# Cross attention on one core: 64-row score products in pairs, and a new order of TensorE's step

## The chip, the cores and the metric

The kernel runs on one core of a Trainium2 chip. The metric is the device time of one execution in microseconds (us).

## The reference, cut to what matters

A block of 16 samples; each has 256 rows of x (128 channels) and 64 rows of context. 16 heads of 8 channels, a padding mask over the keys, softmax, projection, residual, and an MLP of 512 hidden channels with exact GELU. All in float32.

```python
xq = layer_norm(x, qn_w, qn_b);  ctx = layer_norm(context, cn_w, cn_b)
q = (xq @ q_w).reshape(B, N, H, D);  kv = (ctx @ kv_w).reshape(B, M, 2, H, D)
attn = jnp.einsum('bnhd,bmhd->bhnm', q, k) * scale
attn = jax.nn.softmax(jnp.where(xa_mask[:, None], neg, attn), axis=-1)
x = x + jnp.einsum('bnhm,bmhd->bnhd', attn, v).reshape(B, N, C) @ proj_w + proj_b
x = x + gelu(layer_norm(x, n2_w, n2_b) @ fc1_w + fc1_b) @ fc2_w + fc2_b
```

## The kernel before, in words

All engines are programmed by hand with semaphores; each has its own stream, and the order in a stream is the order of the code. There are B = 16 samples, N = 256 queries, M = 64 keys, G = 4 groups of HG = 4 heads, R = HG x D = 32 rows of one group.

*Precision by slots.* q and k are split into a high part (what the fp32r format of TensorE's fast products holds) and a low part. The 128 rows of `qs` and `ks` are four slots of 32 rows (a slot row is a channel of one group); q slots 0 and 1 hold the high part, 2 and 3 the low one, and for k slots 0 and 2 hold high and 1 and 3 low, so that one product over 128 rows sums all four partial products. `slot_rows(s)` (L288) says which partitions form a slot: slot 0 is partitions 0 to 31, slot s over 0 is every third partition from 31 + s. `key_slot` and `slots` on SyncE (SP) copy khl and qhl into the slots by DMA.

*Block-diagonal keys.* `k_slots` (L397) on GpSimd (POOL) makes `kbd`: for each group the keys of its 4 heads side by side (4 x 64 columns), each zero outside the rows of its head, by a product with the selector `hsel`. `k_for_max` (L389) makes `km` in the same way from slot 0 of ks alone, on 32 rows. `prepare_v` makes `vbd` from the values.

*One sample.* Scores are computed twice. `scores_for_max` (L1060) multiplies qm (32 rows of q, the mask and more) with km, 8 matmuls per sample; VectorE reduces each of four banks (`maxima`, L845), `max_transposed` transposes the maxima and ScalarE copies them back into qm (`mct_copied`), from where they enter the second scores. `scores(b, k, turn)` (L1082) makes the transposed scores of group k: two halves a of 2 heads (128 columns of kbd) against 256 queries, each a product of kbd and qs over 128 rows and a product of rsel and qm that adds maxima and mask, into `t_bank[k % 2]`. ScalarE's `exps(b, k, par)` (L627) makes the exponentials of one bank into `pt`; a score call waits for the exponentials that used its bank last. `numerator` and `denominator` (L1107 on) multiply pt with vbd and vsel in tiles of 128 rows x 32 columns of the array (`weighted`, `tile_position=(0, R * q)`), both into the bank `od`; ScalarE's `inverse` and VectorE's `quotient` make the quotient, `project` multiplies with proj_w, VectorE adds the residual.

*Order.* `steps` (L234) calls each engine's `step(i, turn)` for i = 0 to 14: the samples are staggered, so that step i has the scores of sample i, the maxima of i + 1 transposed, the products for the maxima of i + 2, q of i + 3, the numerators and denominators of i - 1 and the projection of i - 2. TensorE's step before (L1189): scores of groups 0 and 1; x transposed; maxima transposed; products for maxima 0 and 1; scores 2; products 2; project_q; scores 3; products 3; numerator, denominators; project. ScalarE's step (L636): normalise of sample i + 3, inverse of i - 2, then four exps with mct_copied and x_copied behind the first and q_high behind the second. Behind the steps stand the last sample and then the MLP in 8 chunks (`mlp`, `chunk_steps`), which the change leaves alone but for one place of `h_high(0, 0)`.

*TensorE's helper.* All products are recorded at line 1016, the body of `mm`; the tiles' names tell them apart.

## Time and profile before

| | us |
|---|---|
| median of 3 runs | 189.85 (188.59 to 190.0) |
| the profiled execution | 189.31 |
| its span | 187.5 |
| TensorE (PE) busy | 171.0 |
| weight loads (PEld) busy | 142.2 |
| VectorE (DVE) busy | 126.5 |
| ScalarE (ACT) busy | 124.1 |
| GpSimd (POOL) busy | 99.7 |

The profile is one execution. A matmul's end is modelled and its time overlaps with that of its successors, so busy times of TensorE don't add up; starts are measured. A name such as bank<-qs,kbd is output <- inputs, 128\*128 are rows and columns of the array in use, and 128x256 is the output. "[0.30 <-ACT pt L632]" behind a row is the time for which the engine stood idle before it and what ended that.

### The profile page before, as it was taken

How to read it: one execution, taken by the hardware profiler on the slowest of the kernel's cores; microseconds unless marked ns; L12 is line 12 of the kernel's file. 1: busy time of each engine (PE TensorE's matmuls, PEld its weight loads, DVE VectorE, ACT ScalarE, POOL GpSimd, SP SyncE). 2: the span in 40 equal slices, each digit the busy share in tenths (PEclk: the TensorE clock that was granted, in tenths of full speed). 3: DMA queues.
4: the chain of work that ended last, by engine and by line, in shares of the span. 5: the costliest groups of instructions: out<-in, count | busy, mean ns of one | idle time of the engine just before them, and what ended most of it. 6: DMA issues, size and time to landing. Idle time of an engine off the chain costs nothing.

```text
span 187.5 us, 4360 instructions
## 1 busy us (share of the span) xinstructions
PE 171.0 (91%) x1502; PEld 142.2 (76%) x1502; DVE 126.5 (67%) x380; ACT 124.1 (66%) x258; POOL 99.7 (53%) x83
## 2 busy tenths in 40 slices
PE   0388878899999999999999999999899999999994
PEld 0366667877887698779877877666798998899893
DVE  7996598567998677997789888378888134141111
ACT  4878958678777777887778766746897336426500
POOL 8305799399888679787977767300132202202200
PEclk9999999999999999999999999999999999999999
DMA  4966999897688677668774650000002101102103
GB/s 170 347 177 206 200 196 201 227 220 185 215 205 174 171 191 171 151 159 168 155 206 123 167 144 3 0 3 0 0 0 59 31 25 58 56 0 59 56 0 112
DMA packets 24497, 23.40 MB, mean 125 GB/s; under 512 B 2176, under 2 KB 22912, under 8 KB 24480
## 3 DMA queue, kind: packets, MB, share of 16 engines
q1 hardware_dynamic: 24432, 23.05, 48.8%
q8 instruction: 9, 0.15, 0.4%
q0 software_dynamic: 48, 0.13, 0.3%
q14 instruction: 8, 0.07, 0.1%
HBM read 4.30 MB, written 2.10 MB: 34 GB/s over the span
## 4 chain that ended last, share of the span: by engine, by line
PE 81%; ACT 6%; DVE 6%; DMA 4%; issue 2%; DVEq 0%; SPq 0%; ACTq 0%
PE bank L1016 75%; DMA qm<-qhl 2%; DMA cs<-in_ctx 2%; PE bank L1053 2%; PE bank L1079 2%; PE bank L1242 2%; DVE mc L850 1%; PE bank L1029 1%; ACT pt L632 1%; DVE stats L803 1%; ACT L695 1%; ACT pt L704 1%; DVE qhl L842 1%; ACT qhl L554 1%; DVE cn L814 1%
## 5 line engine op out<-in xcount | busy, mean ns | idle before, releaser
L850 DVE TENSOR_REDUCE mc<-bank 128x8 f32<-128x512 f32 x64 | 40.8, 682 | 2.8 <-PE bank L1016 2.7
L632 ACT ACTIVATE pt<-bank 128x512 f32<-128x512 f32 x64 | 36.6, 596 | 6.4 <-PE bank L1016 6.2
L399 POOL TENSOR_TENSOR kbd<-ks,consts 128x1024 fp32r<-128x1024 f32 x16 | 30.6, 1913 | 12.2 <-PE bank L1016 12.1
L391 POOL TENSOR_TENSOR km<-ks,consts 32x1024 fp32r<-32x1024 f32 x16 | 30.5, 1906 | 11.6 <-DMA ks<-khl 10.4
L1016 PE MATMUL bank<-qs,kbd 128*128 128x256 f32 x128 | 35.7, 307 | 0.6 <-ACT pt L632 0.3
L704 ACT ACTIVATE pt<-bank,b 128x512 f32<-128x512 f32 x32 | 21.7, 690 | 19.3 <-PE bank L1016 19.2
L486 POOL TENSOR_TENSOR cs<-x,row 128x512 f32<-128x512 f32 x8 | 10.3, 1290 | 44.6 <-DVE cn L965 31.7
L1016 PE MATMUL bank<-qm,rsel 128*128 128x256 f32 x128 | 32.2, 280 | 0.0
L1016 PEld LDWEIGHTS bank<-w,pt 128*128 128x128 f32 x256 | 29.7, 192 | 0.6
L1016 PE MATMUL bank<-w,pt 128*128 128x128 f32 x256 | 29.7, 275 | 0.0
L1016 PEld LDWEIGHTS bank<-qs,kbd 128*128 128x128 f32 x128 | 24.1, 188 | 3.8 <-issue 1.7
L1016 PE MATMUL bank<-qs,w1hl 128*128 128x512 f32 x96 | 26.4, 410 | 0.5 <-DVE qs L957 0.5
L1016 PE MATMUL bank<-km,qm 128*128 128x256 f32 x128 | 23.6, 292 | 1.2 <-issue 0.6
L1016 PEld LDWEIGHTS bank<-qm,rsel 128*128 128x128 f32 x128 | 24.2, 189 | 0.1
L1016 PEld LDWEIGHTS bank<-qs,w1hl 128*128 128x128 f32 x96 | 16.8, 189 | 4.0 <-DVE qs L957 0.7
L1016 PEld LDWEIGHTS bank<-km,qm 128*128 128x128 f32 x128 | 18.0, 189 | 2.0 <-issue 1.6
L965 DVE TENSOR_TENSOR cn<-bank,cs 128x512 f32<-128x512 f32 x7 | 4.8, 692 | 20.5 <-PE bank L1016 20.5
L1016 PE MATMUL bank<-pt,vbd 128*32 128x256 f32 x256 | 17.1, 385 | 0.3 <-ACT pt L632 0.3
L1016 PE MATMUL bank<-pt,consts 128*32 128x256 f32 x256 | 16.8, 379 | 0.0
L539 ACT ACTIVATE xn<-xs,shift,rstd 128x128 f32<-128x128 f32 x32 | 13.9, 493 | 0.0
L416 POOL TENSOR_TENSOR vbd<-vraw,consts 128x256 f32<-128x256 f32 x16 | 10.2, 637 | 5.3 <-PE bank L1016 5.3
L563 ACT ACTIVATE lnd<-bank 128x256 f32<-128x256 f32 x16 | 6.2, 385 | 9.6 <-PE bank L1016 8.1
(108 smaller groups left out, 268.7 us busy)
## 6 DMA issues: line engine op xcount, KB each, us to landing
qs<-qhl SPq DMA_DIRECT2D x64, 128.0 KB, 3.2
qm<-maskt SPq DMA_DIRECT2D x16, 256.0 KB, 3.7
ks<-khl SPq DMA_DIRECT2D x16, 128.0 KB, 2.7
qm<-qhl SPq DMA_DIRECT2D x16, 128.0 KB, 3.3
out<-cn SPq DMA_DIRECT2D x7, 256.0 KB, 2.2
xs<-in_x SPq DMA_DIRECT2D x2, 512.0 KB, 6.5
xs<-in_x SPq DMA_DIRECT2D x4, 256.0 KB, 3.6
w<-in_weights SPq DMA_DIRECT2D x3, 256.0 KB, 3.7
```

The lines of the kernel that those rows point to most:

```text
L391: nc.gpsimd.tensor_tensor(km[par][0:R, :, :, :], ks[0:R, :, ds(M * b, M)].bitcast(F32).unsqueeze(2).to_broadcast([R, G, HG, M]), hsel[0:R, ...
L399: nc.gpsimd.tensor_tensor(kbd[par][:, :, :, :], ks[:, :, ds(M * b, M)].bitcast(F32).unsqueeze(2).to_broadcast([P, G, HG, M]), hsel[:, :].u ...
L416: nc.gpsimd.tensor_tensor(vbd[par][:, :, :, :], vraw[:, ds(b, 1), :].rearrange("p o (q r) -> p (o q) r", q=G).unsqueeze(2) .to_broadcast([ ...
L486: nc.gpsimd.tensor_tensor(x1b[par][:, :, :], x1[:, ds(CH * j, CH), :], row[:, 1:2, :].to_broadcast([P, CH, C]), ALU.add).then_inc(x1b_done, 1)
L539: last = nc.scalar.activation(xn[par][:, t, :], xs[:, ds(TB * b + t, 1), :].squeeze(1), ACT.Identity, bias=shift[:, ds(NC + TB * b + t, 1) ...
L563: nc.scalar.activation(lnd[:, :], nd[:, N:2 * N], ACT.Ln).then_inc(ln_done, 1)
L632: nc.scalar.activation(pt[par][:, 2 * k:2 * k + 2, :], t_bank[k % 2][:, :].rearrange("p (j n) -> p j n", j=2), ACT.Exp, scale=SCALE).then_ ...
L704: nc.scalar.activation(gl[par][:, k, :], s_bank[k][:, :], ACT.Gelu, bias=b1[:, k:k + 1])\
L850: nc.vector.tensor_reduce(mc[par][:, t, RX + 8 * half:RX + 8 * half + 8], s_bank[k][:, :].rearrange("p (h m) -> p h m", m=M), AX.X, ALU.ma ...
L965: nc.vector.tensor_tensor(yo[par][:, :, :], t_bank[par][:, :].rearrange("p (t c) -> p t c", t=CH), x1b[par][:, :, :], ALU.add).then_inc(y_ ...
L1016: return nc.tensor.matmul(o, lhsT, rhs, start=start, stop=stop, **kw)
L1053: last = nc.tensor.transpose(xt_bank(b)[:, P * t:P * t + P], xn[par][:, t, :], ident[:, :])
```

## The change

What it does, in words:

- `slot_rows(s)` is every fourth partition from s, so slot row r lies on partitions 4r to 4r + 3. Heads 0 and 1 of a group then fill the lower 64 partitions, heads 2 and 3 the upper 64.
- `kbd` shrinks to 2 x 64 columns per group (selector `esel`: which of a pair of heads); the heads of a pair have 64 of the 128 rows.
- The high part of k for km has its own tile `kb` (32 partitions), filled by `key_bounds(n)`, four new DMAs of 128 KB; two of them wait for km_done.
- `scores(b, k, turn)` is called for k = 0 and 2 alone and does two groups: pair a of heads goes to bank a, by a product over 64 rows with `tile_position=(M * a, 0)`. It waits for the exponentials of both banks.
- TensorE's step: scores 0; x and maxima transposed; all four products for maxima; project_q; numerator; scores 2; denominators; project.
- ScalarE's step: `normalise` stands behind q_high and is one sample further ahead (i + 4). In the code behind the steps, `exps(B - 1, 3, 1)` stands ahead of `h_high(0, 0)`, and the two calls of scores with odd k are gone.

```diff
@@ -128,7 +129,8 @@
         xt = sb("xt", [P, N], F32)
         qhl = [sb(f"qhl{p}", [P, 2, N], F32R) for p in range(2)]
         qs = [sb(f"qs{p}", [P, G, N], F32R) for p in range(4)]
-        kbd = [sb(f"kbd{p}", [P, G, HG, M], F32R) for p in range(2)]
+        kbd = [sb(f"kbd{p}", [P, G, 2, M], F32R) for p in range(2)]
+        kb = [sb(f"kb{p}", [R, G, 4 * M], F32R) for p in range(2)]
         vbd = [sb(f"vbd{p}", [P, G, 2, R], F32) for p in range(2)]
         mc = [sb(f"mc{p}", [P, TB, P], F32) for p in range(2)]
         qm = [sb(f"qm{p}", [P, G, N], F32R) for p in range(4)]
@@ -287,7 +289,7 @@
 
             def slot_rows(s):
 
-                return slice(0, R) if s == 0 else slice(R + s - 1, P, G - 1)
+                return slice(s, P, G)
 
             def key_slot(n, part, s):
 
@@ -295,7 +297,15 @@
                 cols = slice(256 * n, 256 * n + 256)
                 sp.wait_ge((k_hi, k_split)[part], min(n, 2) + 1)
                 sp.dma_start(ks[slot_rows(s), :, cols].bitcast(F32), khl[:, part, cols].bitcast(F32))\
-                  .then_inc(ks_first if n == 0 and s == 0 else ks_loaded[n], 16)
+                  .then_inc(ks_loaded[n], 16)
+
+            def key_bounds(n):
+
+                sp.wait_ge(k_hi, min(n, 2) + 1)
+                if n >= 2:
+                    sp.wait_ge(km_done, 4 * (n - 1))
+                sp.dma_start(kb[n % 2][:, :, :].bitcast(F32), khl[:, 0, 256 * n:256 * n + 256].bitcast(F32))\
+                  .then_inc(kb_loaded[n], 16)
 
             def key_slots(n, parts=(0, 1)):
 
@@ -320,6 +330,7 @@
             sp.wait_ge(mask_ready, 1)
             for b in range(2):
                 copy_mask(sp, b, b)
+            key_bounds(0)
             key_slots(0)
             sp.dma_start(w[:, W1:W2], weights[:, W1:W2]).then_inc(ld_f, 16)
             copy_mask(sp, 2, 2)
@@ -327,6 +338,7 @@
             slots(1, 1)
             slots(2, 2)
             copy_mask(sp, 3, 3)
+            key_bounds(1)
             key_slots(1, (0,))
             slots(3, 3)
             key_slots(1, (1,))
@@ -342,6 +354,8 @@
                 if 4 <= b < 12:
                     n, part, s = 1 + b // 4, b % 4 // 2, (0, 2, 1, 3)[b % 4]
                     key_slot(n, part, s)
+                if b in (6, 10):
+                    key_bounds(2 + b // 10)
                 if b in (5, 6, 7):
                     load_x(b - 2)
                 if b == 13:
@@ -390,7 +404,7 @@
 
                 nc.gpsimd.tensor_tensor(
                     km[par][0:R, :, :, :],
-                    ks[0:R, :, ds(M * b, M)].bitcast(F32).unsqueeze(2).to_broadcast([R, G, HG, M]),
+                    kb[b // 4 % 2][:, :, M * (b % 4):M * (b % 4) + M].bitcast(F32).unsqueeze(2).to_broadcast([R, G, HG, M]),
                     hsel[0:R, :].unsqueeze(1).unsqueeze(3).to_broadcast([R, G, HG, M]), ALU.mult)\
                     .then_inc(km_done, 1)
 
@@ -398,8 +412,8 @@
 
                 nc.gpsimd.tensor_tensor(
                     kbd[par][:, :, :, :],
-                    ks[:, :, ds(M * b, M)].bitcast(F32).unsqueeze(2).to_broadcast([P, G, HG, M]),
-                    hsel[:, :].unsqueeze(1).unsqueeze(3).to_broadcast([P, G, HG, M]), ALU.mult)\
+                    ks[:, :, ds(M * b, M)].bitcast(F32).unsqueeze(2).to_broadcast([P, G, 2, M]),
+                    esel[:, :].unsqueeze(1).unsqueeze(3).to_broadcast([P, G, 2, M]), ALU.mult)\
                     .then_inc(kbd_done, 1)
 
             def prepare(b, par):
@@ -629,7 +646,8 @@
 
                     wait(act, od_mm, b - 1)
                 act.wait_ge(t_mm, 4 * b + k + 1)
-                nc.scalar.activation(pt[par][:, 2 * k:2 * k + 2, :],
+                first = 4 * (k // 2) + k % 2
+                nc.scalar.activation(pt[par][:, first:first + 3:2, :],
                                      t_bank[k % 2][:, :].rearrange("p (j n) -> p j n", j=2),
                                      ACT.Exp, scale=SCALE).then_inc(exp_done, 1)
 
@@ -648,10 +666,9 @@
                     exps(0, 3, par)
                     mct_copied(1, 1)
                     return
-                if has(i + 3):
-                    if i in (1, 5, 9):
-                        act.wait_ge(scales_ready, 2 + i // 4)
-                    normalise(i + 3, 1 - par)
+                if i == 1:
+                    act.wait_ge(scales_ready, 2)
+                    normalise(4, 0)
                 if has(i - 2):
                     inverse(i - 2)
                 for k in range(4):
@@ -663,10 +680,14 @@
                         mct_copied(i + 1, (turn + 1) % 4)
                     if k == 0 and has(i + 3):
                         x_copied(i + 3)
+                    if k == 0 and i == 1:
+                        v_copied(3)
                     if k == 1 and has(i + 3):
                         q_high(i + 3, (turn + 3) % 4)
-                    if k == 2 and i == 1:
-                        v_copied(3)
+                    if k == 1 and has(i + 4):
+                        if i in (4, 8):
+                            act.wait_ge(scales_ready, 2 + i // 4)
+                        normalise(i + 4, par)
                     if k == 3 and i in (3, 7):
                         seeds(3 + i // 7, NC + LATE[3 + i // 7], 8)
                     if k == 3 and i == B - 3:
@@ -1086,16 +1107,21 @@
                     pe.wait_ge(kbd_done, b + 1)
                     pe.wait_ge(qs_loaded[turn], copied_slots(b, turn))
                     pe.wait_ge(mct_done, b + 1)
-                if isinstance(b, int) and b == 0 and k < 2:
-
-                    pe.wait_ge(v_ready, 1 + k)
-
-                wait(pe, exp_done, 4 * b + k - 1)
-                for a in range(2):
-                    o = t_bank[k % 2][:, N * a:N * a + N]
-                    mm(o, kbd[par][:, k, 2 * a:2 * a + 2, :], qs[turn][:, k, :], True, False)
-                    last = mm(o, rsel[:, 2 * k + a, :], qm[turn][:, 0, :], False, True)
-                last.then_inc(t_mm, 1)
+                if isinstance(b, int) and b == 0 and k == 0:
+
+                    pe.wait_ge(v_ready, 2)
+
+                wait(pe, exp_done, 4 * b + k)
+                for e in range(2):
+                    for a in range(2):
+                        rows = slice(M * a, M * a + M)
+                        mm(t_bank[a][:, N * e:N * e + N], kbd[par][rows, k + e, :, :], qs[turn][rows, k + e, :],
+                           True, False, tile_position=(M * a, 0))
+                    for a in range(2):
+                        last = mm(t_bank[a][:, N * e:N * e + N], rsel[:, 2 * (k + e) + a, :], qm[turn][:, 0, :],
+                                  False, True)
+                        if e == 1:
+                            last.then_inc(t_mm, 1)
 
             def weighted(nd, par, lhs, off, a):
 
@@ -1191,9 +1215,8 @@
                 if isinstance(i, int) and i == 0:
                     first_step()
                     return
-                for k in range(2):
-                    if has(i):
-                        scores(i, k, turn)
+                if has(i):
+                    scores(i, 0, turn)
                 if isinstance(i, int) and i == 1:
                     values(2)
                 if has(i + 3):
@@ -1202,25 +1225,20 @@
                     x_transposed(i + 3, 1 - par)
                 if has(i + 1):
                     max_transposed(i + 1, 1 - par)
-                for k in range(2):
+                if isinstance(i, int) and i == 1:
+                    values(3)
+                for k in range(4):
                     if has(i + 2):
                         scores_for_max(i + 2, k, ahead)
+                if has(i + 3):
+
+                    pe.wait_ge(mct_done, i + 2)
+                    project_q(i + 3)
+                if has(i - 1):
+                    numerator(i - 1, 1 - par)
                 if has(i):
                     scores(i, 2, turn)
-                if has(i + 2):
-                    scores_for_max(i + 2, 2, ahead)
-                if has(i + 3):
-
-                    pe.wait_ge(mct_done, i + 2)
-                    project_q(i + 3)
-                if isinstance(i, int) and i == 1:
-                    values(3)
-                if has(i):
-                    scores(i, 3, turn)
-                if has(i + 2):
-                    scores_for_max(i + 2, 3, ahead)
                 if has(i - 1):
-                    numerator(i - 1, 1 - par)
                     denominator(i - 1, 1 - par, 0)
                     denominator(i - 1, 1 - par, 1)
                 if has(i + 3):
@@ -1325,15 +1341,18 @@
 
 def slot_row(p):
 
-    return p if p < R else (p - R) // (G - 1)
+    return p // G
 
 
 def constants():
 
     ident = np.eye(P, dtype=np.float32)
     hsel = np.zeros((P, HG), np.float32)
+    for p in range(R):
+        hsel[p, p // D] = 1
+    esel = np.zeros((P, 2), np.float32)
     for p in range(P):
-        hsel[p, slot_row(p) // D] = 1
+        esel[p, slot_row(p) // D % 2] = 1
     vsel = np.zeros((P, 2, R), np.float32)
     for p in range(P):
         for a in range(2):
```

## Rows read from the trace of the kernel before

**Rows 1.** The page: busy time of TensorE, share of the span, instructions; granted clock in 40 slices.
```profile
PE 171.0 (91%) x1502; PEld 142.2 (76%) x1502; DVE 126.5 (67%) x380; ACT 124.1 (66%) x258; POOL 99.7 (53%) x83
...
PEclk9999999999999999999999999999999999999999
```

**Rows 2.** The chain's shares; then two steps of the loop: us, busy (and count) of each engine, clock, DMA.
```profile
PE 81%; ACT 6%; DVE 6%; DMA 4%; issue 2%; DVEq 0%; SPq 0%; ACTq 0%
...
67.66:73.88 6.22, 6.22 (x69) 5.03 (x67) 5.08 (x14) 4.76 (x11) 5.08 (x5) 1.00 0.72 172
80.17:86.40 6.23, 6.23 (x69) 5.03 (x67) 5.42 (x17) 4.77 (x12) 5.11 (x5) 1.00 0.75 166
```

**Rows 3.** The page's groups: the products of one score call.
```profile
L1016 PE MATMUL bank<-qs,kbd 128*128 128x256 f32 x128 | 35.7, 307 | 0.6 <-ACT pt L632 0.3
...
L1016 PE MATMUL bank<-qm,rsel 128*128 128x256 f32 x128 | 32.2, 280 | 0.0
```

**Rows 4.** Timeline of TensorE in a score call: start us, us, engine, line, operation.
```profile
97.77 0.28 PE L1016 MATMUL bank<-qs,kbd 128*128 128x256 f32 x1
97.89 0.28 PE L1016 MATMUL bank<-qm,rsel 128*128 128x256 f32 x1
...
98.36 0.28 PE L1016 MATMUL bank<-qm,rsel 128*128 128x256 f32 x1
```

**Rows 5.** Timeline of TensorE: numerators with the denominators right behind them.
```profile
118.93 1.07 PE L1016 MATMUL bank<-pt,vbd 128*32 128x256 f32 x16
119.82 1.05 PE L1016 MATMUL bank<-pt,consts 128*32 128x256 f32 x16
```

**Rows 6.** The same view: numerators and denominators apart, with full products between.
```profile
122.38 1.07 PE L1016 MATMUL bank<-pt,vbd 128*32 128x256 f32 x16
123.38 0.39 PE L1016 MATMUL bank<-qs,kbd 128*128 128x256 f32 x1
123.61 0.28 PE L1016 MATMUL bank<-qm,rsel 128*128 128x256 f32 x1
...
123.84 0.28 PE L1016 MATMUL bank<-qm,rsel 128*128 128x256 f32 x1
124.05 1.07 PE L1016 MATMUL bank<-pt,consts 128*32 128x256 f32 x16
```

**Rows 7.** Timeline of TensorE: the end of a step of the loop and the next one's start.
```profile
102.37 1.05 PE L1016 MATMUL bank<-pt,consts 128*32 128x256 f32 x16
103.34 0.71 PE L1016 MATMUL bank<-w,on 128*128 128x128 f32 x4
103.81 0.37 PE L1016 MATMUL bank<-qs,kbd 128*128 128x256 f32 x1
```

**Rows 8.** Timeline of TensorE at the start: first use of kbd, and a wait.
```profile
26.20 0.28 PE L1016 MATMUL bank<-qs,kbd 128*128 128x256 f32 x1
...
31.95 0.35 PE L1016 MATMUL bank<-qs,kbd 128*128 128x256 f32 x1 [0.26 <-ACT qm L569]
```

**Rows 9.** Timeline of ScalarE: exponentials, one and two in a row.
```profile
98.26 0.60 ACT L632 ACTIVATE pt<-bank 128x512 f32<-128x512 f32 x1 [0.31 <-PE bank L1016]
...
101.17 1.08 ACT L632 ACTIVATE pt<-bank 128x512 f32<-128x512 f32 x2
```

**Rows 10.** Timeline of GpSimd: the first kbd, and one of a step with its vbd.
```profile
20.05 1.90 POOL L399 TENSOR_TENSOR kbd<-ks,consts 128x1024 fp32r<-128x1024 f32 x1
...
101.40 1.92 POOL L399 TENSOR_TENSOR kbd<-ks,consts 128x1024 fp32r<-128x1024 f32 x1 [1.04 <-PE bank L1016]
103.53 0.64 POOL L416 TENSOR_TENSOR vbd<-vraw,consts 128x256 f32<-128x256 f32 x1 [0.21 <-PE bank L1016]
```

**Rows 11.** The page: busy share of the DMA engines in 40 slices; issues of the key slots.
```profile
DMA  4966999897688677668774650000002101102103
...
ks<-khl SPq DMA_DIRECT2D x16, 128.0 KB, 2.7
```

More of the change, by code:

```diff
@@ L58 @@
 NVEC = 6 + KH
-NCONST = P + NVEC + HG + 2 * R
+NCONST = P + NVEC + HG + 2 + 2 * R
 WQ, WK, WV, WP, W1, W2 = 0, C, 2 * C, 3 * C, 4 * C, 4 * C + HID
@@ L84, in xattn_block @@
         hsel = consts[:, P + NVEC:P + NVEC + HG]
-        vsel = consts[:, P + NVEC + HG:NCONST].rearrange("p (a r) -> p a r", a=2)
+        esel = consts[:, P + NVEC + HG:P + NVEC + HG + 2]
+        vsel = consts[:, P + NVEC + HG + 2:NCONST].rearrange("p (a r) -> p a r", a=2)
         row = sb("row", [P, 2, C], F32)
@@ L183, in xattn_block @@
             sem("cn_ready"), sem("ct_tr"), sem("ct_ready"), sem("ct_twice"), sem("k_mm"), sem("k_hi"), sem("k_split"))
-        ks_loaded, ks_first = [sem(f"ks_loaded{n}") for n in range(4)], sem("ks_first")
+        ks_loaded, kb_loaded = ([sem(f"ks_loaded{n}") for n in range(4)], [sem(f"kb_loaded{n}") for n in range(4)])
         wk_ready, wv_ready, cshift_ready, cn1_ready = sem("wk_ready"), sem("wv_ready"), sem("cshift_ready"), sem("cn1_ready")
@@ L422, in _ @@
             pool.wait_ge(ld_v, 16)
-            pool.wait_ge(ks_first, 16)
+            pool.wait_ge(kb_loaded[0], 16)
             k_for_max(0, 0)
             k_for_max(1, 1)
-            pool.wait_ge(ks_loaded[0], 48)
+            pool.wait_ge(ks_loaded[0], 64)
             k_slots(0, 0)
@@ L454, in two @@
                 project_bias(first + 1)
+            pool.wait_ge(kb_loaded[1], 16)
             pool.wait_ge(ks_loaded[1], 64)
@@ L459, in _ @@
             two(4)
+            pool.wait_ge(kb_loaded[2], 16)
             pool.wait_ge(ks_loaded[2], 64)
@@ L465, in _ @@
             two(8)
+            pool.wait_ge(kb_loaded[3], 16)
             pool.wait_ge(ks_loaded[3], 64)
@@ L690, in _ @@
             exps(B - 1, 2, 1)
+            exps(B - 1, 3, 1)
             h_high(0, 0)
-            exps(B - 1, 3, 1)
             inverse(B - 2, s_bank[3])
@@ L1175, in first_step @@
                 scores(0, 0, 0)
-                scores(0, 1, 0)
                 x_transposed(3, 1)
@@ L1181, in first_step @@
                 scores(0, 2, 0)
-                scores(0, 3, 0)
                 pe.wait_ge(qlo_done, 4)
@@ L1215, in step @@
                     project_q(i + 3)
-                if isinstance(i, int) and i == 1:
-                    values(3)
-                if has(i):
-                    scores(i, 3, turn)
-                if has(i + 2):
-                    scores_for_max(i + 2, 3, ahead)
                 if has(i - 1):
                     numerator(i - 1, 1 - par)
+                if has(i):
+                    scores(i, 2, turn)
+                if has(i - 1):
                     denominator(i - 1, 1 - par, 0)
@@ L1293, in _ @@
             scores(B - 1, 0, 3)
-            scores(B - 1, 1, 3)
             pe.wait_ge(mct_done, B)
@@ L1304, in _ @@
             h_transposed(0, 0)
-            scores(B - 1, 3, 3)
             project(B - 3, 1, s_bank[2])
@@ L1346, in constants @@
                 rsel[H * part + 2 * j + e, j, M * e:M * e + M] = 1
-    return ident, hsel, vsel, rsel
+    return ident, hsel, esel, vsel, rsel
 def by_partition(rows, tiles):
@@ L1376 @@
     rows = np.broadcast_to(np.stack([a["proj_b"], a["fc2_b"]]), (P, 2, C))
-    ident, hsel, vsel, rsel = constants()
-    consts = np.concatenate([ident, vecs, hsel, vsel.reshape(P, 2 * R)], axis=1)
+    ident, hsel, esel, vsel, rsel = constants()
+    consts = np.concatenate([ident, vecs, hsel, esel, vsel.reshape(P, 2 * R)], axis=1)
     arrays = {"x": by_group(by_partition(a["x"], NT)), "ctx": by_partition(a["ctx_1024"], NC), "mask": mask, "mask_t": mask_t,
```

1 line of the change is left out of this document (removed).

## The prediction, made before the changed kernel ran

> **What bounds the kernel now.** I read the busy shares first, then the chain that ended last, then single steps of the main loop, then single instructions inside a step. TensorE is busy 91% of the span at a granted clock of 1.0 throughout (that is the 2.4 GHz level) [rows 1], and the chain lies 81% on it [rows 2]. A step of the loop (one sample's attention) takes 6.22 to 6.23 us, and TensorE is busy for all of it, while VectorE is busy 5.1 to 5.4, ScalarE 4.8 and GpSimd 5.1 [rows 2]. So a step lasts as long as TensorE's instructions need, and what is added to or taken from TensorE there shows in full; what leaves GpSimd shows as nothing. The busy numbers of a matmul can't be summed: a 256-column matmul is shown with 280 to 307 ns [rows 3], but in a run of score products six start from 97.77 to 98.36, which is 0.59 / 5 = 0.118 us apart [rows 4]. I count in starts.
>
> **The change on TensorE, part by part.** Three edits touch its stream.
>
> (a) The products with kbd. There are 8 of 128 rows per sample (128 in all [rows 3]). They become 8 of 64 rows, in 4 pairs, the two of a pair on the upper and the lower half of the array and into different banks. If the two run beside each other, one start interval of 0.118 goes per pair, less a small stagger: I take 0.11, so 4 x 0.11 = 0.44 us a sample. That tiles can run beside each other shows at the numerators: 16 instructions of 256 columns, 32 columns wide in the array, start in 119.82 - 118.93 = 0.89 us, 0.056 each [rows 5], half of 0.118. Those are tiles by columns; tiles by rows are nowhere in this trace. Bounds: 0 (they run one after the other) to 0.12 a pair.
>
> (b) The shape of the array in use. Each pair (shape 64x128) is followed by two full products with rsel (128x128), then the next pair. The trace has no change to 64x128, but it has changes between 128x128 and 128x32, and they are not free. Near the end one numerator group already stands alone between full products: it starts at 122.38, the full score product behind it at 123.38, the next at 123.61, the fourth at 123.84, and the denominators at 124.05 [rows 6]. With no change of shape, the numerators take 0.89 [rows 5] and the four products 4 x 0.118 = 0.47, so the denominators would start 1.36 after 122.38; they start 1.67 after. The excess is 0.31 us. It splits in two: leaving the narrow shape costs 1.00 - 0.89 = 0.11 before the first wide product and 0.23 - 0.118 = 0.11 before the second, whose predecessor has its weights still to load; entering costs 0.21 - 0.118 = 0.09 between 123.84 and 124.05. So: about 0.20 to go to a shape with 128-column weights (I take a little less than the 0.22 of rounded starts, so that the parts give the 0.31), and 0.11 to go to 32-column weights. The same shows at the end of an ordinary step: the sixteen denominator instructions need 0.97 to the next full product where the numerators need 0.89 to the next narrow one [rows 5, 7].
>
> Per sample, the new order goes full to half rows, back, to half rows, back (first score call), and the same again in the second call: 8 changes, all to 128-column weights. If each costs what the measured one does: 8 x 0.20 = 1.60 us. Bounds of one: 0 (the hardware treats half rows and full rows alike) to 0.22; between them, 0.10 (the array empties, but the next weights load meanwhile). I take 0.20: the nearest rows are changes of shape on the same engine with the same weight size.
>
> The Trainium skill, "TensorEngine Tiling (Array Packing)", Key Properties, says that changing the tiling mode drains TensorE, while changing only the tile doesn't, and it lists 64x128 as a mode apart from 128x128. By that rule the 8 changes are paid; its section Theoretical Speedup promises up to twice the rate for 64 rows, and by that alone the kernel would gain. The trace agrees with the first for 128x32 [rows 6] and has nothing on half rows.
>
> (c) The order. The numerators now stand alone between project_q and the second score call, and the denominators behind it, where the two were joined (steps 1 to 14). The stretch behind the numerators, into half rows, is already among the 8 of (b). New is one more entry to the narrow shape before the denominators: 0.11. The last samples have this split already [rows 6]. Moving the last two groups of products for maxima up changes no count.
>
> Sum per step: 1.60 + 0.11 - 0.44 = +1.27 us. Steps 1 to 14: 17.8. Sample 0: 1.60 - 0.44 = 1.2, of which a part lies beside waits that TensorE has there (0.26 at 31.95 [rows 8] and its like). The last sample: one of its 8 changes exists already, so 1.40 - 0.44 = 1.0. Together 20.0; I take off 0.8 for the waits at both ends, since ScalarE and VectorE set part of the time there: +19.2. The profiled execution took 189.3 us (span 187.5 and 1.8 around it); 0.5 less than the median 189.85 and within the spread of the runs shown, so I make no correction: 189.3 + 19.2 = **208.5 us**.
>
> **The rest, each at nothing in the forecast.**
> - Banks. A score call now fills both banks, and the next call waits for both exponentials (before, for the one of the same bank). The tightest place is from the second call of a step to the first of the next. The product that ends a call to the start of its exponential takes 98.26 - 97.89 = 0.37 [rows 4, 9], two exponentials 1.08 [rows 9], and I allow 0.1 for the return; the first bank is complete one product (0.12) earlier: 1.43 us. Meanwhile TensorE has the change (0.21), denominators (103.34 - 102.37 = 0.97) and project (103.81 - 103.34 = 0.47) [rows 7]: 1.65. So 0.2 us of cover; with it gone, a step would pay what is missing, and the next late thing is ScalarE's own queue. There normalise moved behind q_high, one sample earlier: 0.9 us of work before the third exponential, while TensorE still does project_q and numerators; ScalarE is busy 4.8 of 6.2 [rows 2].
> - kbd on GpSimd writes 512 instead of 1024 elements a partition: 1.92 us [rows 10] to about half; 16 times, some 15 us of GpSimd time. It waits for TensorE (1.04 us of idle before it [rows 10]), not TensorE for it: hidden, worth 0. Bounds of one: 0.64 (the 256-element vbd [rows 10]) to 1.92. At the start km and kbd come after each other (first kbd at 20.05, first use at 26.20 [rows 8, 10]), so 0 there too.
> - Four more DMAs of 128 KB (kb), in SP's queue ahead of the key slots; their like lands in 2.7 us [rows 11]. Key slots and all behind them start later by the issue of one. The first km waits for the first kb as it waited for the first slot. The first third of the span has busy DMA engines [rows 11], so I put 0 to 0.7 us on the start and take 0, as 6 us lie between kbd and its use. The other three are asked for samples ahead. The wait on km_done ahead of two of them blocks the mask and slots behind it on SP, but that km was made three samples earlier.
> - next_mask waits for a sample's last score product, now behind the numerators, some 1 us later; the mask is needed at the second next step, over 6 us on.
>
> **Rivals.**
> - *Half rows cost no change of shape.* Then the only new prices are the way from numerators into the second score call (0.20) and into the denominators (0.11), against 0.44: -0.13 a step, x 14 = -1.8, and -0.44 for each of samples 0 and 15: 189.3 - 2.7 = 186.6 us, faster. For it: no row shows half rows, and both halves have the same columns. Against: the change from 128x128 to 128x32 also keeps all cells in use and still costs. It decides by the price of the other seven changes: over 0.13 / 7 = 0.02 us each, a step loses.
> - *A change costs half (0.10), as the weights load meanwhile.* 8 x 0.10 + 0.11 - 0.44 = 0.47 a step: 6.6, and 0.6 for the ends: 196.5. For it: weight loads are preloaded in every run of equal shapes. Against: after the lone numerators the second product came late by 0.11, which is the weights not being there [rows 6].
> - *No price, but the pair doesn't overlap* (the change doesn't do what it says): +0.31 x 14 = 4.3: 193.6. For it: 128-column weight loads may be what sets the 0.118. Against: the tiles of rows 5.
> - *Full price and no overlap*: 208.5 + 64 x 0.11 = 215.5.
>
> **How the numbers follow.** Full price 0.49, half price 0.13, free changes 0.30, free without overlap 0.05, full price without overlap 0.03. The likeliest alone has 204 to 212 (0.17 to 0.22 for each of the 8 x 16 - 1 = 127 changes that are new, around 0.20: -3.8 to +2.5, and the ends). The range must reach to the free case, as 0.30 can't be left out: 186 to 212. A measurement of this kernel can tell about 1% (1.9 us) from no change. Free changes give 186.6, 1.7% under the median: most of that case (0.24) is faster by over 1%, the rest (0.06), with a wait on exponentials in it, and a little of the middle cases within 1%: 0.08. Slower 0.68.
>
> **What would show it.** Right: inside a score call two kbd matmuls start within 0.02 us, the first rsel product 0.2 to 0.3 us later, and the next pair again later than 0.118 after the second; a step takes 7.4 to 7.6 us, TensorE's weight loads show gaps put down to issue; kbd at about 1.0 us; no waits on exponentials. Wrong: steps of 6.1 us or less (changes of shape between half and full rows free), kbd starts 0.118 apart within a pair (no overlap), or a TensorE waiting for exponentials or for slots at the first score call of a step.

## The result, and the profile after

The changed kernel takes 212.22 us in the median (211.45 to 212.75, 4 runs), the kernel before 189.93; the ratio is 1.118, 95% interval 1.111 to 1.125. The profiled execution took 212.75 us with a span of 211.0, 23.5 more than before. I had forecast 208.5 and a range up to 212.0: the direction and the price of a change of shape held, but the time lies outside the range, as waits that I had put at nothing came on top.

The page of the changed kernel: busy time, the clock, kbd on GpSimd, and the weight loads of the rsel products, last with the same group of the kernel before (L1016); then two steps of the loop (us, busy and count of PE, PEld, DVE, ACT and POOL, clock, DMA share).

```profile
PE 192.4 (91%) x1502; PEld 142.2 (67%) x1502; DVE 127.2 (60%) x380; ACT 124.9 (59%) x258; POOL 87.2 (41%) x83
...
PEclk9999589999999999999999999999999999999999
...
L413 POOL TENSOR_TENSOR kbd<-ks,consts 128x512 fp32r<-128x512 f32 x16 | 16.6, 1040 | 48.8 <-PE bank L1037 48.8
...
L1037 PEld LDWEIGHTS bank<-qm,rsel 128*128 128x128 f32 x128 | 19.0, 188 | 8.2
...
L1016 PEld LDWEIGHTS bank<-qm,rsel 128*128 128x128 f32 x128 | 24.2, 189 | 0.1
```

```profile
70.86:78.69 7.83, 7.69 (x67) 4.98 (x66) 5.02 (x14) 4.89 (x13) 4.32 (x4) 1.00 0.45 131
94.43:102.26 7.83, 7.69 (x67) 4.97 (x66) 5.06 (x11) 4.87 (x13) 4.32 (x4) 1.00 0.42 118
```

TensorE does the same 1502 instructions [rows 1]. A step takes 7.83 us where it took 6.22 [rows 2], while VectorE and ScalarE do in it what they did before within 0.4 us, and GpSimd does 0.8 us less. kbd on GpSimd fell from 1.92 us [rows 10] to 1.04, and nothing came of it. The weight loads of the rsel products show the changes of shape. A half-row pair stands ahead of every second one of these loads, and the engine's idle time before the group grew from 0.1 us to 8.2: 64 times 0.13 us. The same group has 4.3 us in e1 below, with 32 such changes, 16.3 in e4 with 128, and 0.0 in e2 with none.

One step on TensorE, from the second score call to project_q of the next step (start us, us, engine, line, operation):

```profile
103.02 1.07 PE L1037 MATMUL bank<-pt,vbd 128*32 128x256 f32 x16
104.02 0.39 PE L1037 MATMUL bank<-qs,kbd 64*128 64x256 f32 x2
104.33 0.50 PE L1037 MATMUL bank<-qm,rsel 128*128 128x256 f32 x2
104.77 0.39 PE L1037 MATMUL bank<-qs,kbd 64*128 64x256 f32 x2
105.08 0.50 PE L1037 MATMUL bank<-qm,rsel 128*128 128x256 f32 x2
105.52 1.07 PE L1037 MATMUL bank<-pt,consts 128*32 128x256 f32 x16
106.52 0.71 PE L1037 MATMUL bank<-w,on 128*128 128x128 f32 x4
107.16 0.38 PE L1037 MATMUL bank<-qs,kbd 64*128 64x256 f32 x2
107.47 0.50 PE L1037 MATMUL bank<-qm,rsel 128*128 128x256 f32 x2
107.90 0.38 PE L1037 MATMUL bank<-qs,kbd 64*128 64x256 f32 x2
108.21 0.51 PE L1037 MATMUL bank<-qm,rsel 128*128 128x256 f32 x2
108.55 0.38 PE L1074 MATMUL bank<-consts,xn 128*128 128x128 f32 x2
108.77 0.38 PE L1100 MATMUL bank<-consts,mc 128*128 128x128 f32 x2
108.91 1.19 PE L1037 MATMUL bank<-km,qm 128*128 128x256 f32 x8
110.24 0.67 PE L1037 MATMUL bank<-xt,wq 128*128 128x256 f32 x2
```

Read the distances of the starts. Both half-row products of a pair are in one row (x2): they start together, and a block of two half-row and two full products takes 107.90 - 107.16 = 0.74 us. Four full products in a row need 4 x 0.118 = 0.47 [rows 4]. The overlap saved its 0.11 to 0.12 (a row of two half-row products lasts 0.38 us, no longer than the row of a single one in e4 below), and the two changes of shape took 0.74 - 0.47 + 0.12 = 0.39, or 0.20 each: 0.31 from a pair to the first full product, 0.43 for the two full products up to the next pair. The numerators alone take 104.02 - 103.02 = 1.00 and the entry to the denominators 0.44 for two products, just as at the end of the kernel before [rows 6].

What I had not counted is the last row. Eight products for maxima start at 108.91 and project_q at 110.24, 1.33 us later, where the eight need 1.03 (e9 below has the same eight with numerators at once behind them, after 103.30 - 102.18 = 1.12, of which 0.09 is the entry to the narrow shape; in step 1 of the changed kernel, which has no such wait, the distance is 1.03 as well). ScalarE in the same stretch:

```profile
108.69 0.60 ACT L650 ACTIVATE pt<-bank 128x512 f32<-128x512 f32 x1 [1.20 <-PE bank L1037]
109.31 0.38 ACT L586 ACTIVATE qm<-bank 16x256 fp32r<-16x256 f32 x1
109.72 0.38 ACT L563 ACTIVATE xt<-bank 128x256 f32<-128x256 f32 x1
```

project_q needs x in `xt` and the maxima out of `misc`. Both copies stand behind the first exponential on ScalarE; that one starts at 108.69, as its bank is now complete only with the whole score call (before, after half of it), and the copies end at 109.69 and 110.10. TensorE waits from 109.94 to 110.24: 0.30 us, in every step from 2 to 12. The list of what the matmuls waited for shows nothing of it, since their modelled ends cover it. The chain of waits does: it has 13% on ScalarE where it had 6% [rows 2], and in each of these 11 steps it leaves TensorE behind the first score call, passes through the exponential and both copies, and comes back with project_q (start us, us, what):

```profile
PE 74%; ACT 13%; DVE 4%; DMA 4%; issue 3%; ACTq 0%; DVEq 0%; SPq 0%
...
108.69 0.52 ACT pt L650
109.31 0.38 ACT qm L586
109.72 0.39 ACT xt L563
110.11 0.14 issue
110.24 6.19 PE bank L1037 x52
```

### The profile page after: what moved, and what is told of

It is laid out like the page before. It is cut to its first block, busy times and chain, and to the rows that moved or that the text cites. A ratio compares the mean times of both kernels' runs of the same rounds, so it can differ in the third digit from the quotient of the medians.

```text
span 211.0 us, 4364 instructions
## 1 busy us (share of the span) xinstructions
PE 192.4 (91%) x1502; PEld 142.2 (67%) x1502; DVE 127.2 (60%) x380; ACT 124.9 (59%) x258; POOL 87.2 (41%) x83
## 4 chain that ended last, share of the span: by engine, by line
PE 74%; ACT 13%; DVE 4%; DMA 4%; issue 3%; ACTq 0%; DVEq 0%; SPq 0%
PE bank L1037 72%; ACT pt L650 4%; ACT qm L586 2%; DMA qm<-qhl 2%; ACT xt L563 2%; DMA cs<-in_ctx 2%; PE bank L1260 2%; DVE stats L824 1%; ACT xn L556 1%; ACT L716 1%; ACT pt L725 1%; ACT khl L550 1%; PE bank L1050 1%; DVE cn L835 0%; DVE on L891 0%
## 5 line engine op out<-in xcount | busy, mean ns | idle before, releaser
L413 POOL TENSOR_TENSOR kbd<-ks,consts 128x512 fp32r<-128x512 f32 x16 | 16.6, 1040 | 48.8 <-PE bank L1037 48.8
L405 POOL TENSOR_TENSOR km<-kb,consts 32x1024 fp32r<-32x1024 f32 x16 | 30.5, 1906 | 11.7 <-DMA kb<-khl 7.2
L725 ACT ACTIVATE pt<-bank,b 128x512 f32<-128x512 f32 x32 | 21.8, 690 | 19.3 <-PE bank L1037 19.2
L1037 PE MATMUL bank<-qs,kbd 64*128 64x256 f32 x128 | 24.6, 381 | 1.3 <-ACT qm L586 1.1
L1037 PEld LDWEIGHTS bank<-qm,rsel 128*128 128x128 f32 x128 | 19.0, 188 | 8.2
L1037 PEld LDWEIGHTS bank<-qs,kbd 64*128 64x128 f32 x128 | 12.0, 183 | 14.9 <-issue 7.4
L1037 PE MATMUL bank<-km,qm 128*128 128x256 f32 x128 | 20.8, 310 | 1.0 <-DMA qm<-qhl 1.0
L879 DVE TENSOR_TENSOR x<-x,bank 128x256 f32<-128x256 f32 x16 | 6.7, 420 | 24.0 <-PE bank L1037 24.0
L1037 PE MATMUL bank<-xt,wq 128*128 128x256 f32 x32 | 10.7, 415 | 2.9 <-DVE qhl L863 1.3
```

The costliest lines, as they stand in the source:

```text
L405: nc.gpsimd.tensor_tensor(km[par][0:R, :, :, :], kb[b // 4 % 2][:, :, M * (b % 4):M * (b % 4) + M].bitcast(F32).unsqueeze(2).to_broadcast( ...
L413: nc.gpsimd.tensor_tensor(kbd[par][:, :, :, :], ks[:, :, ds(M * b, M)].bitcast(F32).unsqueeze(2).to_broadcast([P, G, 2, M]), esel[:, :].un ...
L725: nc.scalar.activation(gl[par][:, k, :], s_bank[k][:, :], ACT.Gelu, bias=b1[:, k:k + 1])\
L879: nc.vector.tensor_tensor(x1[:, ds(TB * b, TB), :], x1[:, ds(TB * b, TB), :], pj[:, 0:N].rearrange("p (t c) -> p t c", t=TB), ALU.subtract ...
L1037: return nc.tensor.matmul(o, lhsT, rhs, start=start, stop=stop, **kw)
```

## The experiments

Eleven kernels. "Step" is the distance of two transposes of maxima in the steady part of the loop: mostly 6.22 to 6.28 us before, 7.82 to 7.91 in the changed kernel. One step of the kernel before takes 6.99, as TensorE waits 0.50 us in it for a DMA of qm; the changed kernel has no such step. The runs were taken in three sessions, in which the kernel before had medians of 189.3 to 190.1, so small differences between runs of different sessions are good to about 1 us. Starts that lie closer than a row shows are taken from the same trace.

### e1: fewer changes of shape, same products

```diff
                         mm(t_bank[a][:, N * e:N * e + N], kbd[par][rows, k + e, :, :], qs[turn][rows, k + e, :],
-                           True, False, tile_position=(M * a, 0))
+                           e == 0, False, tile_position=(M * a, 0))
+                for e in range(2):
                     for a in range(2):
                         last = mm(t_bank[a][:, N * e:N * e + N], rsel[:, 2 * (k + e) + a, :], qm[turn][:, 0, :],
-                                  False, True)
+                                  False, e == 1)
```

> The changed kernel, but inside a score call the four half-row products stand first and the four rsel products behind them: 4 changes of shape per sample where it had 8; same products, same waits. Theory (a change of shape costs 0.20 us): a step falls from 7.83 by 4 x 0.20 = 0.80 to 7.03 us, the time from 212.2 by 16 x 0.80 = 12.8 to 199.4. Rival (the new order and the waits on both banks make the loss, the shapes little): 210 to 212.

201.11 us (200.92 to 201.42), ratio 1.057 (1.049 to 1.066). Step 7.04 (101.04 to 108.08 below), 0.79 less for 4 changes less: 0.20 each. The rival, that order and waits make nearly all of the loss, is out. TensorE in e1, one call and the transposes of two steps:

```profile
99.80 0.50 PE L1037 MATMUL bank<-qs,kbd 64*128 64x256 f32 x4
100.24 0.74 PE L1037 MATMUL bank<-qm,rsel 128*128 128x256 f32 x4
100.82 0.38 PE L1074 MATMUL bank<-consts,xn 128*128 128x128 f32 x2
101.04 0.38 PE L1100 MATMUL bank<-consts,mc 128*128 128x128 f32 x2
101.17 1.19 PE L1037 MATMUL bank<-km,qm 128*128 128x256 f32 x8
102.51 0.67 PE L1037 MATMUL bank<-xt,wq 128*128 128x256 f32 x2
...
108.08 0.38 PE L1100 MATMUL bank<-consts,mc 128*128 128x128 f32 x2
```

The time came out 1.7 above the expectation; a part of it is that two steps, those with a late variance on VectorE, took 7.52 and 7.53, which e2 explains.

### e2: the new order with full rows

kbd is made for four heads again (`esel` four wide), and the products are `kbd[par][:, k + e, 2 * a:2 * a + 2, :]` with `qs[turn][:, k + e, :]` over 128 rows, with no tile position, so that the half rows are gone. Slots, kb, DMAs and order stay. (h2's second buffer lies in the space of ct, as kbd is larger.)

> The changed kernel with everything of its order, slots and DMAs, but kbd made for four heads again and its products over 128 rows: no change between half and full rows, no pairs. Theory: per step 7 of the changes fall away (the one behind the numerators stays), 1.40, and the overlap of the pairs goes with them, 0.44: 7.83 - 0.96 = 6.87 us; 14 x 0.96 and 1.16 for each of the samples at the ends: 212.2 - 15.8 = 196.4. What is left over the kernel before is the split of the numerators (0.31 a step) and TensorE's wait ahead of project_q (0.30 a step). Rival (order and waits make the loss): 208 to 212.

200.54 us (200.3 to 201.32), ratio 1.055 (1.046 to 1.064). So half rows cost 11.7 of the 22.3 us, and the order, with no half row in it, the other 10.6. Step 6.93, 0.90 less than with half rows: seven changes at 0.19, less 0.44. Both theory and size hold for the shapes; the sum was 4.1 too low. About half of that is a wait that appeared where VectorE is late: two steps took 7.56 and the two behind them 7.11, and over the whole run TensorE waits 2.8 us in four places for the quotient, where the changed kernel has 0.6 in one. 0.06 a step makes another 0.8; the rest is open. One of the waits on TensorE:

```profile
80.10 0.67 PE L1037 MATMUL bank<-xt,wq 128*128 128x256 f32 x2
81.34 1.07 PE L1037 MATMUL bank<-pt,vbd 128*32 128x256 f32 x16 [0.56 <-DVE on L891]
```

The numerators now stand before the second score call, so they need the quotient of the sample before (`on_done`) earlier in the step; when VectorE makes a late variance inside quotient, it comes 0.56 us late. In the changed kernel the longer step hid this but for 0.08.

### e3: the copies ahead of the exponential

```diff
+                    if k == 0 and i > 1:
+                        if has(i + 1):
+                            mct_copied(i + 1, (turn + 1) % 4)
+                        if has(i + 3):
+                            x_copied(i + 3)
                     if has(i):
                         exps(i, k, par)
```

(with the two calls behind the exponential kept for step 1)

> The changed kernel, but on ScalarE the copies of the transposed maxima and of x stand ahead of the first exponential from step 2 on. Theory (project_q waits 0.30 us a step for x_copied, which stands behind an exponential that needs the whole score call): project_q starts 0.2 to 0.3 us earlier, a step takes 7.55 to 7.63, the time is 208.7 to 209.5. Rival (all of the added time is changes of shape; the wait only takes the place of another): 211.5 to 212.5.

210.53 us (210.24 to 211.6), ratio 1.109 (1.099 to 1.118). Step 7.70: 0.13 gained, not the 0.2 to 0.3 I had put down. TensorE and ScalarE in e3:

```profile
106.80 0.38 PE L1103 MATMUL bank<-consts,mc 128*128 128x128 f32 x2
106.94 1.20 PE L1040 MATMUL bank<-km,qm 128*128 128x256 f32 x8
108.15 0.67 PE L1040 MATMUL bank<-xt,wq 128*128 128x256 f32 x2
```

```profile
107.22 0.38 ACT L586 ACTIVATE qm<-bank 16x256 fp32r<-16x256 f32 x1 [1.72 <-PE bank L1103]
107.62 0.39 ACT L563 ACTIVATE xt<-bank 128x256 f32<-128x256 f32 x1
```

From the products for maxima to project_q it is 1.21 (1.33 before this edit, 1.03 without a wait). The copies alone, one behind the other, end at 108.01, so 0.18 stays whatever stands behind them. The wait is for the two copies; its cause is not the exponential alone, but also that only 0.94 us of products stand between the transposes and project_q, where the old order had 1.17 us.

### e4: twice the changes, no pairs

```diff
                            True, False, tile_position=(M * a, 0))
-                    for a in range(2):
                         last = mm(t_bank[a][:, N * e:N * e + N], rsel[:, 2 * (k + e) + a, :], qm[turn][:, 0, :],
```

> The changed kernel with each half-row product followed at once by its own rsel product: 16 changes of shape per sample for 8, and no pair side by side. Theory (0.20 a change, 0.11 an overlap): per sample 8 x 0.20 + 4 x 0.11 = 2.04 us more, 212.2 + 32.6 = 244.8. Rival (the price is paid once per call, or waits hide it): under 225.

241.92 us (240.92 to 242.6), ratio 1.273 (1.263 to 1.284). Step 9.71, 1.88 more (2.04 expected; the wait ahead of project_q is 0.12 shorter, as the first bank is complete earlier). Inside a call every start is 0.31 behind the last:

```profile
105.04 0.38 PE L1037 MATMUL bank<-qs,kbd 64*128 64x256 f32 x1
105.35 0.38 PE L1037 MATMUL bank<-qm,rsel 128*128 128x256 f32 x1
105.67 0.38 PE L1037 MATMUL bank<-qs,kbd 64*128 64x256 f32 x1
```

0.31 is 0.118 for the product and 0.19 for the change. With e1, the changed kernel and e4 the step is 7.04, 7.83, 9.71 for 4, 8 and 16 changes a sample: the price is paid once per change, with nothing that hides it.

### e5: slots and DMAs alone

The kernel before with `slot_rows`, `kb` and `key_bounds` of the change and nothing else (kbd for four heads from a selector of its own).

> The kernel before, with only the new slot rows, the tile kb and its four DMAs (kbd stays at four heads, products over 128 rows, the old order). Theory: these parts cost nothing in the steps (6.22 to 6.28 us each) and 0.4 to 0.7 us at the start, as the first products for maxima wait for q's DMA, which stands one 128 KB copy further back in the queue: 190.2 to 190.6, ratio 1.002 to 1.004. Rival (the DMAs carry a part of the loss): 191.5 or more.

189.1 us (188.46 to 189.78, 12 runs), ratio 0.997 (0.994 to 1.0004): no loss. The steps take 6.22 to 6.34, but for one of 6.94, the like of the 6.99 in the kernel before. The first product for maxima starts at 21.79 for 21.55, less than I had put down.

### e6: the queue at the start

```diff
-            copy_mask(sp, 2, 2)
             slots(0, 0)
+            copy_mask(sp, 2, 2)
```

> The changed kernel, with the mask copy of sample 2 behind the slots of sample 0 in SP's queue, so 256 KB less stand ahead of q's first slots. Theory: the first product for maxima starts 0.3 to 0.7 us before the 22.26 of the changed kernel, the rest moves with it, and the time is 211.2 to 211.9. Rival (that wait is not the queue's): first product at 22.2, time unchanged.

212.95 us (211.03 to 213.1, 5 runs), ratio 1.124 (1.118 to 1.130). The first product for maxima starts at 21.09, 1.17 us earlier than in the changed kernel and 0.6 earlier than in any other kernel with the new order (21.72 to 22.57), so that wait is the queue's. The time doesn't show it: inconclusive. Most of what was won is lost again before the first kbd product, which starts at 26.54 here and at 26.73 to 27.03 in the other profiles whose clock does not fall there (e3, e8, e10). What makes the start unsteady is the clock. In the profile of the changed kernel TensorE stands idle for 0.97 us ahead of 22.26, for DMA qm<-qhl, and then its granted clock is 0.50, the 1.2 GHz level, while the first products for maxima run (us, busy of PE, PEld, DVE, ACT, POOL, clock, DMA share):

```profile
18.00:20.00 2.00, 1.20 (x5) 0.69 (x6) 1.45 (x10) 1.75 (x7) 2.00 (x2) 1.00 0.96 248
20.00:22.00 2.00, 1.29 (x10) 1.16 (x9) 0.36 (x2) 2.00 (x5) 1.47 (x2) 0.87 1.15 194
22.00:24.00 2.00, 1.74 (x8) 1.77 (x9) 0.93 (x2) 1.06 (x1) 0.00 (x0) 0.50 1.15 255
...
26.00:28.00 2.00, 2.00 (x11) 2.00 (x10) 1.79 (x8) 0.97 (x2) 2.00 (x4) 0.50 0.70 206
```

Ahead of the fall TensorE was busy 1.20 and 1.29 us of two stretches of 2. In e6's profile the clock is 1.00 from end to end. Of the changed kernel's four runs two had a mean clock of 0.984 (212.75 and 212.56 us) and two 1.0 (211.45 and 211.88), so this seems worth about 1 us, and it comes and goes between executions of one program. In the kernel before the time doesn't follow it: 188.8 us at 0.991 and 190.78 at 1.0.

### e7: numerators joined to the denominators

```diff
-                if has(i - 1):
-                    numerator(i - 1, 1 - par)
                 if has(i):
                     scores(i, 2, turn)
                 if has(i - 1):
+                    numerator(i - 1, 1 - par)
                     denominator(i - 1, 1 - par, 0)
```

> The changed kernel with the numerators behind the second score call, joined to the denominators. Theory: one entry to the 32-column shape goes (0.11), all else stays, as the exponentials of the first call are done 0.2 us ahead of the second: step 7.72, time 210.7. Rival (without the numerators as cover the second score call waits for the exponentials of both banks): a step of 7.83 or more, 212 and above.

211.84 us (210.41 to 213.23), ratio 1.118 (1.111 to 1.125). Step 7.67 (7.72 expected); the time is 1.1 above the expectation and can't be told from no change. In its profile the granted clock fell at the start and once more from 138 to 142 us (0.57 there). Up to step 12 no second score call waits for an exponential, so it doesn't need the numerators as cover. In steps 13 and 14, where fewer products stand between the two calls, it waits 0.48 and 1.43 us (at 130.75 and 137.94), where the changed kernel has 0.2 in all; that can account for the 1.1 us over the expectation.

### e8 and e11: full rows, joined, with the copies first or not

e8 joins the edits of e2, e3 and e7; e11 those of e2 and e7.

> The changed kernel with full-row products, the copies ahead of the first exponential, and numerators joined to denominators: of the new order only the place of the products for maxima and of project_q is left. Theory: no half rows, no split; left is 0.19 us a step that TensorE waits for the two copies: step 6.41, 189.8 + 13 x 0.19 + 0.6 at the start = 192.9. Rival (some other part of the change has a cost of its own): 194.5 or more.

> The kernel of e2_full with the numerators joined to the denominators, the copies where the change has them. Theory: no split (0.31) and no wait for the quotient in the late steps; the wait ahead of project_q stays: step 6.60, time 194.5. In e8 the copies stood first and the two exponentials behind them came too late for the second score call; here they don't, so this is faster than e8's 198.3. Rival (the second call waits for both banks whatever stands first): 198 or more.

e8: 198.31 us (198.29 to 198.38), ratio 1.047 (1.041 to 1.052), 5.4 over my expectation. e11: 194.4 (194.14 to 194.65), ratio 1.024 (1.019 to 1.029), as expected. e8's misses teach more. With the copies first, both exponentials come later, and the second score call, which wants both banks, waits for them in every step:

```profile
99.16 0.67 PE L1040 MATMUL bank<-xt,wq 128*128 128x256 f32 x2
100.05 0.50 PE L1040 MATMUL bank<-qs,kbd 128*128 128x256 f32 x2 [0.21 <-ACT pt L650]
...
101.18 1.07 PE L1040 MATMUL bank<-pt,vbd 128*32 128x256 f32 x16
```

Step 6.95 against 6.59 in e11. project_q starts 0.13 earlier behind the products for maxima, and the score call behind it 0.49 later (0.89 us behind project_q, 0.40 in e11). So a wait on both banks is real, but in the steady steps it needs the copies ahead of the exponentials: e7 and e11 have the first exponential ahead of the copies and no numerators as cover, and show it only in steps 13 and 14 (1.9 us in all). My expectation for e8 had looked at one wait and not at what the reordering did to the next.

### e9 and e10: the numerators ahead of project_q

```diff
+                if has(i - 1):
+                    numerator(i - 1, 1 - par)
                 if has(i + 3):
                     pe.wait_ge(mct_done, i + 2)
                     project_q(i + 3)
-                if has(i - 1):
-                    numerator(i - 1, 1 - par)
```

e9 is the changed kernel with this edit, e10 is e2 with it.

> The changed kernel with the numerators ahead of project_q instead of behind it. Theory (project_q waits 0.31 us a step for the two copies on ScalarE that stand behind the first exponential): the wait goes, as 1.0 us of numerators covers it, and one more change to 128-column weights comes (numerators to project_q, then project_q to half rows): -0.31 + 0.20 = -0.11, step 7.72, 210.7. Rival (the 0.31 is something of project_q's own and not a wait): +0.20, step 8.03, 215.

> The kernel of e2_full (new order, full rows) with the numerators ahead of project_q. Theory: the wait of 0.31 goes and no change of shape comes, as project_q and the scores have the same: step 6.93 - 0.31 = 6.62 where nothing else waits; the numerators then want the quotient of the sample before 0.6 us earlier, so the three steps with late variances or scales, which waited 0.56 and 0.17, wait longer. 200.5 - 13 x 0.31 + 1.5 = 198.0. Rival (the wait moves to the quotient in every step): 200 or more.

e9: 213.64 us (213.21 to 213.98), ratio 1.125 (1.120 to 1.131); e10: 202.86 (202.59 to 203.79), ratio 1.071 (1.065 to 1.076). Both missed what I expected, by 2.9 and 4.9 us. e10 is slower than its parent e2; e9's ratio can't be told from the changed kernel's, but its steps take 7.98 us on average where the changed kernel's take 7.85. And yet the wait ahead of project_q went: the undisturbed steps are 7.64 (from 7.83, with one change of shape more) and 6.55 (from 6.93). In e9, products for maxima and numerators at once behind them:

```profile
102.18 1.20 PE L1037 MATMUL bank<-km,qm 128*128 128x256 f32 x8
103.30 1.07 PE L1037 MATMUL bank<-pt,vbd 128*32 128x256 f32 x16
```

The other steps pay more than that, 8.1 and 8.56 in e9, 7.0 to 8.0 in e10. Who waits for whom on TensorE in e10 (us in total, times, longest):

```profile
PE bank L1037 <- DVE on L891: 8.9, 10, 1.4
```

That is the quotient, wanted 0.8 us earlier in the step than in e2 (the numerators start 1.13 us behind the first product for maxima where nothing waits, and 1.93 behind it in e2). The time ahead of project_q is thus shown to be a wait; in these two kernels other steps pay it back to another one.

## Why the prediction was right or wrong

*The bound held but for one wait.* A step lasted as long as TensorE's starts and the 0.30 us below, and what left GpSimd was worth nothing in a step.

*The price of a change of shape held.* I had taken 0.20 us from 128x32 tiles; half rows cost 0.19 to 0.20 (e1, e4, the blocks of 0.74). The block of a pair and two full products came out as the sum says: 0.47 + 0.40 - 0.12. The rivals with free or half-priced changes, and those without an overlap, are out: both of a pair start together, and e4 loses what it should. Two of the signs that I had named did not serve. A step was to take 7.4 to 7.6 us and took 7.83. And gaps of the weight loads put down to issue tell nothing of half rows: they are 19.2 us in the changed kernel and 18.0 in e2, which has none. By the Trainium skill, "TensorEngine Tiling (Array Packing)", Key Properties, a change of the tiling mode drains the engine; that rule spoke against the change, and these runs agree with it for 64x128, with 0.2 us a change.

*The overlap held*: 0.11 to 0.12 a pair, 0.44 to 0.47 us a sample, against 1.6 us of changes.

*The step that failed is the one on banks and on ScalarE's order, costed at nothing.* I looked for the wait that the new score call brings at its own next call (1.43 us needed, 1.65 there, and that was right), and at normalise; I did not follow what stands behind the first exponential on ScalarE, the two copies, nor who waits for those, project_q. It costs 0.30 us in 11 of the 12 steps that have a project_q: 3.3 us. With it my sum per step is 1.27 + 0.30 = 1.57, and 7.83 - 6.23 = 1.60 was measured. Over ten steps of the two profiles (transposes of maxima at 41.75 and 105.06 before, 45.99 and 124.44 after) the difference is 15.1 us, 1.51 a step, as the kernel before has its step of 6.99 there.

*The start was costed at nothing and cost up to 2 us, and more behind it.* The first kbd product starts at 28.26 for 26.20 [rows 8]. 0.7 of it stands ahead of the first products for maxima (22.26 for 21.55). From there to the first kbd product it takes 6.00 us where it took 4.65. In e3, whose granted clock is 1.00 there, it takes 5.00, so 1.0 goes with the lower clock, and of the other 0.35 us 0.23 is a wait for `vraw`: the first call is now for both banks and waits for the second batch of values too. Then the first score call of sample 1 waits 1.07 us for the copy of its maxima, where it waited 0.26 [rows 8]. I had bounded the start at 0.7 and taken 0; I had no term for the clock. e5 puts the share of the slots and the four new DMAs at 0.2, and its time shows no loss.

*The split of the numerators was sized right for its shapes and hides a wait.* It was put at 0.31 on its own. Full rows joined and split (e11 and e2) differ by 6.93 - 6.59 = 0.34 a step, and by 6.1 us in all: 14 x 0.34 = 4.8 and some 1.3 for the quotient that then comes late. With half rows the longer step hides that wait: there the split is worth 0.16 a step (7.83 against e7's 7.67) and 0.4 us in all, within the noise, as the joined kernel waits for exponentials in steps 13 and 14.

The whole, from run to run: slots and DMAs 0 (e5); the new places of the products for maxima and project_q +4.3 (e11 over before, where the wait on the copies is the main part with 11 x 0.30 = 3.3); the split +6.1 (e2 over e11); half rows +11.7 (the changed kernel over e2). These are steps of one chain, so their sum says nothing in itself, and the parts depend on the order in which they are taken: with the numerators joined, half rows cost 17.4 (e7 over e11), and the split costs next to nothing after them.

My forecast had +19.2, with 1.27 of 1.60 us a step, and that its total missed by only 3.7 us is partly luck. By its own terms half rows were to cost 14 x 0.96 + 1.16 + 0.96 = 15.6 us and the order 14 x 0.31 = 4.3. Taken as in this chain, half rows cost 11.7 and the order 10.4 (4.3 + 6.1): the two errors stand against each other. What stays open is why the clock falls at the start in some executions and not in others of the same program.

No version beat the kernel before. The best with half rows here is e1, 201.1.

## What to carry to other kernels

Small tiles of TensorE pay only in long runs of one shape: here a change cost 0.20 us, nearly two whole products of 256 columns, and an overlapped pair gave back 0.12. A stretch of half rows has two changes, into it and out of it, so by these two figures (an estimate) four pairs must stand together before anything is gained; e1, with two pairs in a stretch, still has steps of 7.04 against 6.93 in e2 with full rows. When a product is made to fill its banks later, follow every engine that reads them one instruction further: the cost stood not at the exponential that came late, but at two copies queued behind it and the product that needs them. And when TensorE is full, keep the distance that the old order had between a result and the instruction that needs it: each of the reorderings in e8, e9 and e10 took one wait away and brought a longer one, as an average over the steps.

## What the runs showed of the hardware that I had not expected

- Half rows (64x128) and quarter columns (128x32) cost the same to enter and leave, about 0.1 us until the first product of the new shape and 0.1 more for its 128-column weights, which aren't loaded ahead: in e1 the four full products behind a change take 100.82 - 100.24 = 0.58 us, 0.11 more than four in a row. Going straight from one small shape to the other (numerators to half rows) costs one change, as to full rows (1.00 us both times).
- Two half-row products on different halves of the array take the place of one full product: in e1 two pairs and the way out of their shape take 100.24 - 99.80 = 0.44 us, and two full products behind a change, with the way out of theirs, take 107.90 - 107.47 = 0.43 in the changed kernel.
- A wait of TensorE shorter than a matmul's modelled length shows in no list of waits. It shows in the distance of starts: 1.33, 1.21 and 1.03 us for the same eight products.
